# SyncE's transfers behind the landings of the row maxima, weights behind the second store of raw sums, in a gated cross-attention and expert kernel

**Trace summary.** How to read it: one execution, slowest core, us unless ns; L and a number is a source line. 1 busy time by engine, 2 the same in 40 slices (tenths; PEclk the granted TensorE clock), 3 DMA queues, 4 the chain that set the end, 5 groups by cost and what they waited for, 6 DMA issues and landing times.

```text
span 659.3 us, 13257 instructions
## 1 busy us (share of the span) xinstructions
PE 510.3 (77%) x3204; PEld 276.1 (42%) x3205; DVE 454.3 (69%) x1275; ACT 282.2 (43%) x674; POOL 259.2 (39%) x426
## 2 busy tenths in 40 slices
PE   0458777988778898888832799999999999999400
PEld 0134333444334444344311366665665655666200
DVE  3457567767657786777435487887887877888395
ACT  2136666656556665666720233333333333333100
POOL 7122234456546655554457022332332322332200
PEclk9999789889878987899975799999999999999855
DMA  4778788688777787887577222222332222321196
GB/s 113 196 186 223 220 242 231 175 228 240 198 201 216 193 224 204 236 217 204 175 229 220 64 80 90 84 78 77 86 89 77 80 82 83 91 87 51 55 349 234
DMA packets 97083, 105.57 MB, mean 160 GB/s; under 512 B 14585, under 2 KB 84240, under 8 KB 97040
## 3 DMA queue, kind: packets, MB, share of 16 engines
q1 hardware_dynamic: 88544, 87.34, 47.9%
q0 software_dynamic: 6864, 17.32, 7.8%
q10 hardware_dynamic: 1632, 0.39, 0.3%
HBM read 61.62 MB, written 44.97 MB: 162 GB/s over the span
## 4 chain that ended last, share of the span: by engine, by line
PE 52%; DMA 25%; DVE 5%; SPq 5%; issue 5%; POOL 4%; ACT 2%; DVEq 0%; ACTq 0%; POOLq 0%
PE bank L1009 20%; PE bank L1028 10%; DMA area<-mT 9%; PE bank L920 6%; PE bank L901 6%; DMA area<-in_ctx 4%; PE bank L932 4%; DMA xd<-pay,slots 3%; DVE xs L876 3%; PE bank L1019 2%; PE bank L1038 2%; DMA stacks<-work 2%; DMA area<-yd 2%; DMA area<-stacks 1%; POOL xd L502 1%
## 5 line engine op out<-in xcount | busy, mean ns | idle before, releaser
L735 DVE TENSOR_REDUCE mx<-bank 128x2 f32<-128x512 f32 x256 | 172.9, 685 | 86.7 <-PE bank L932 79.7
L582 ACT ACTIVATE work<-bank 128x512 f32<-128x512 f32 x256 | 149.4, 600 | 99.3 <-PE bank L920 98.1
L1009 PE MATMUL bank<-wgu,work 128*128 x316 | 151.7, 603 | 2.0 <-ACT work L652 1.5
L557 POOL DMA_INDIRECT yd<-work,idxc x79 | 77.3, 979 | 179.5 <-DVE work L859 175.9
L920 PE MATMUL bank<-area 128*128 128x256 bf16 x512 | 106.9, 294 | 47.4 <-DMA area<-mT 39.4
L932 PE MATMUL bank<-area 96*128 96x256 bf16 x512 | 109.8, 301 | 10.3 <-DMA area<-stacks 8.4
L901 PE MATMUL bank<-work 128*16 128x256 f32 x1024 | 87.6, 418 | 1.9 <-issue 1.1
L920 PEld LDWEIGHTS bank<-area 128*128 128x128 bf16 x512 | 34.1, 99 | 122.1 <-ACT work L582 56.5
L1028 PE MATMUL bank<-wdn,work 128*128 x316 | 81.6, 381 | 1.9 <-ACT work L664 1.9
L502 POOL DMA_INDIRECT xd<-pay,slots x64 | 64.6, 1009 | 26.8 <-DVE slots L716 14.3
L652 ACT COPY work<-bank 128x256 f32<-128x256 f32 x79 | 29.4, 372 | 103.3 <-PE bank L1019 103.3
(11 more groups left out here) (137 smaller groups left out, 522.3 us busy)
## 6 DMA issues: line engine op xcount, KB each, us to landing
area<-stacks SPq DMA_DIRECT2D x32, 384.0 KB, 6.0
work<-xd SPq DMA_DIRECT2D x79, 136.0 KB, 2.1
wgu<-in_L_ffn_gate_up_proj SPq DMA_DIRECT2D x16, 512.0 KB, 5.5
att_raw<-work SPq DMA_DIRECT2D x32, 256.0 KB
area<-yd SPq DMA_DIRECT2D x16, 512.0 KB, 8.1
stacks<-work SPq DMA_DIRECT2D x16, 384.0 KB, 4.0
stacks<-work SPq DMA_DIRECT2D x32, 192.0 KB, 4.3
area<-in_ctx SPq DMA_DIRECT2D x32, 128.0 KB, 7.1
```

The costliest lines, as they stand in the source:

```text
L557: nc.gpsimd.indirect_dma_start(out=yd, out_offset=IndexOnAxis(idxc[:, slot:slot + 1], 0), in_=ysb[:, slot], in_offset=None, bounds_check=T ...
L582: nc.scalar.activation(prob[:, j], ST[j % 2][:], ACT.Exp, scale=SCALE).then_inc(S["exp_ready"], 1)
L735: nc.vector.tensor_reduce(mx[:, b, 2 * j:2 * j + 2], S1[j % 2][:].rearrange("p (c l) -> p c l", c=2), AX.X, ALU.max).then_inc(S["max_ready ...
L1009: ins = nc.tensor.matmul(GU[slot % 2][:], xT[:, slot % 2, c * P:(c + 1) * P], wgu[:, e, c], start=(c == 0), stop=(c == HC - 1))
```

**Starting point.**

| | before |
|---|---|
| median of three runs | 665.53 us |
| profiled execution, its own time | 661.07 us |
| its span in the profile | 659.3 us |
| TensorE busy in matmuls | 510.3 us, 77% |
| VectorE busy | 454.3 us, 69% |
| ScalarE busy | 282.2 us, 43% |
| GpSimd busy | 259.2 us, 39% |
| chain of waits, share of DMA | 25% |
| chain of waits, `area<-mT` / `area<-in_ctx` / `area<-stacks` | 9% / 4% / 1% |
| mean granted clock of TensorE | 0.906 of full |

**Computes.**

```python
def xattn(q, k, v, gamma):                       # B x 64 x 256, h = 8, dq = 8
    qk = einsum('bhdq,bhdl->bhql', qh, kh) * scale
    sm = softmax(qk, axis=-1)
    return gamma * einsum('bhql,bhdl->bhdq', sm, vh).reshape(B, Dv, Lq)

def ffn(x, ...):                                 # T = 2048, H = D = 256, E = 16
    logits = x @ router_weight.T + router_bias
    top_val, top_idx = top_k(logits, 4)          # softmax over the four
    gate_up = einsum('th,ehd->etd', x, gate_up_proj) + gate_up_proj_bias
    gate, up = min(gate_up[..., ::2], 7), clip(gate_up[..., 1::2], -7, 7)
    out = einsum('etd,edh->eth', (up + 1) * gate * sigmoid(1.702 * gate), down_proj) + down_bias
    return (out * router_scores.T[:, :, None]).sum(axis=0)

x = x + tanh(g_xattn) * xattn(layernorm(x), ctx, ctx, gamma)
x = x + tanh(g_ffn) * ffn(layernorm(x), ...)
```

**Change tried.** In each step SyncE used to wait before the first store of raw sums (`att_raw<-work`) until the maxima of half 1 of the tile before had been copied to `mT`; now it waits until their transfer has landed. The weights used to be issued ahead of the second store of raw sums, as soon as the maxima of half 0 had been copied; now they are issued behind that store, once the transfer of those maxima has landed (with no wait for the first expert).

```diff
                 if s.on(1):
 
-                    sp.wait_ge(S["m_T_copied"], 2 * s.tile(0)[0])
+                    u, uh, r = s.tile(1)
+                    sp.wait_ge(mrow_in[2 * r + 1], 16 * (uh + 1))
                 sums_out(s, 0)
...
                 if t == NT:
                     slot_bias(0, 1)
-                if s.on(0):
-
-                    expert = s.tile(0)[0]
-                    if s.loop or expert > 0:
-                        sp.wait_ge(S["m_T_copied"], 2 * expert + 1)
-                    sp.dma_start(wgu[:, expert], gate_up[expert].rearrange("(c p) f -> p c f", p=P)).then_inc(S["w_in"], 16)
-                    sp.dma_start(wdn[:, expert], down[expert].rearrange("(c p) f -> p c f", p=P)).then_inc(S["w_in"], 16)
                 if t in range(4):
...
                     sp.dma_start(xd[E * REGION:ROWS], zpay[:]).then_inc(S["zero_in"], 16)
                 sums_out(s, 1)
+                if s.on(0):
+
+                    expert, half, r = s.tile(0)
+                    if expert > 0:
+                        sp.wait_ge(mrow_in[2 * r], 16 * (half + 1))
+                    sp.dma_start(wgu[:, expert], gate_up[expert].rearrange("(c p) f -> p c f", p=P)).then_inc(S["w_in"], 16)
+                    sp.dma_start(wdn[:, expert], down[expert].rearrange("(c p) f -> p c f", p=P)).then_inc(S["w_in"], 16)
                 if t in (1, 2, 3):
```

**Predicted.** It took the attention to be bound by transfers TensorE awaits at a step's start. Gains of about 1 us in 13 steps, a few up to 3, less 2 us in two or three, gave about 9 us: 657 us, range 642 to 676.

**Effect.** New time over old: 1.0245, so slower.

The changed kernel takes 673.40 us (median of four runs, 673.06 to 674.48), the kernel before 662.45 us in four runs (655.62 to 666.91). The ratio is 1.0245, 95% interval 1.0191 to 1.0298. The forecast was 657 us, and faster, in a range of 642 to 676 us. 673.40 us lies inside that range, but on the other side of the kernel before: the kernel got slower, which was given a chance of 0.25.

A forecast was written before the change was run, and what follows sets the result against it.

The forecast's parts named there:

- the standing still: SyncE, before the first store of raw sums, waits for the other half's maxima to land: about 2 us later than before.
- the read of the restacked tiles would take over as the wait: In steps waiting for maxima, the read would land near 191.0 us, the maxima before at 191.3; most gain lost.
- 13 steps at about 1 us gained where the read takes over: Attention steps where TensorE waits for the maxima: about 1 us gained in each, a few at up to 3.
- two or three read-bound steps: Attention steps where the chain of part stores and read back is already the wait: each about 2 us longer.
- the one that waited 4.0 us: Attention step shown: maxima transfer starts at 184.53 us, takes 6.77 us to land; TensorE idle for 4.0 of them.
- strongest counter-case: Delayed stores, reads and context loads become the wait in most of 16 steps, about 1 us each: about 680 us.
- The gain of the weights: Without 768 KB of weights in flight, maxima land in about 3.5 us; most of such a step's 4 us wait could go.

The follow-up runs named there:

- that control: The changed kernel with the split parts' stores ahead of the first wait, and that wait again for the copy to `mT`: 674.39 us, ratio 1.0159.

**Why the prediction was wrong.**

**The main cause.** SyncE's new wait before the first store of raw sums makes the kernel slower. With that wait alone the kernel took 676.3 us against 664.4 us before, a ratio of 1.0235, and TensorE waited 50.9 us for the read behind it where it had waited 8.4 us; with the moved weights alone it took 657.3 us; with both it took 673.4 us. SyncE issues in one fixed order, so while it stands still after the copy of the maxima (into `mT`) for the landing of a 12 KB transfer, the stores of the split parts and the read behind them stand still too, and TensorE needs that read to begin the next step.

**The mechanism was seen, and its reach was not.** The prediction named the standing still and put it at about 2 us: with the new wait alone, the first store came 2.8 us after the copy on average instead of 0.9 us, 1.9 us later, and in the changed kernel, where other transfers flew beside the maxima, 3.6 us, 2.7 us later. It also said that the read of the restacked tiles would take over as the wait. It did: TensorE's waits for it went from 8.4 to 25.9 us over the run, those for the maxima from 39.4 to 15.3 us.

**The step that failed** is the sum of gains and losses: "13 steps at about 1 us gained where the read takes over", less 2 us "in each of two or three read-bound steps". It judged the read's path against one step, the one that waited 4.0 us, which was the longest of its stretch, 20.7 us from copy to copy (176.6 to 197.3 us). Most others were shorter: from 121.5 to 307.4 us they took 18.0, 18.0, 19.1, 20.7, 19.4, 18.4, 20.1, 17.9, 17.7 and 16.5 us. The path through landing, part stores and read isn't a delay within a step, it closes on itself: in the changed kernel the turn from 184.4 to 204.6 us is 0.55 us for the copies, 2.18 for the landing, 2.23 for SyncE's issues, 4.21 for the part stores, 5.25 for the read and 5.7 for TensorE's half step, 20.2 us in all. A step of 20.7 us would lose nothing by a turn of that length, and one of 18 us would lose 2, by estimate; the turns are not all alike (16.7 to 22.5 us in the changed kernel). With the first wait alone the steps took 19.66 us on average against 18.65 us before, (338.1 - 33.3) / 31 x 2 against (323.5 - 34.5) / 31 x 2; with both halves 19.54 us. So the loss was to be had in most steps, where the prediction charged it to two or three: TensorE waited for the read in 13 steps with the first wait alone and in 8 in the changed kernel, in one before. The prediction's own strongest counter-case, the chain of stores and reads as the wait in most steps and each about 1 us longer, is close to what happened: 19.54 - 18.65 = 0.9 us, times 15.5 pairs of copies = 13.9 us.

**The gain of the weights was over-counted as well.** The estimate was that without 768 KB of weights beside them the maxima land in about 3.5 us and that this pays in most steps. The landing came out better than that: half 0's maxima, the ones that were late, landed in a median of 5.2 us before and 2.3 us in the changed kernel. That it pays did not hold. The waits for the maxima shrank to 10.5 us with the weights moved alone, 28.9 us less, but the kernel gained at most 7 us (664.4 to 657.3, an interval of the ratio of 0.9898 to 1.0005). The prediction did not charge the second wait: it holds back the context loads that SyncE issues behind the weights, for which ScalarE then waited 35.9 us in 60 to 320 us, against 8.3 us before. With the weights behind the second store but waiting only for the copy, those waits were 14.6 us and the kernel took 636.1 us, a ratio of 0.9617 (0.9512 to 0.9721). So the second wait costs 21 us (657.3 - 636.1), and what it was to protect did not need it: the maxima landed in 2.7 us without it. Even the kernel before shows this in one step: where the weights came 1.9 us after the copy (206.8 us, copy at 204.9), the maxima landed in 2.25 us, and in the eleven others, with the weights 0.3 to 0.9 us after it, in 4.4 to 6.8 us.

**What the two halves do together.** Put into that 636.1 us kernel, the first wait made it 665.7 us, 29.6 us more; beside the old place of the weights it cost 12.0 us by the medians (15.5 us by the ratio of 1.0235), and in the changed kernel 16.1 us. Without the first wait the three kernels lie 28 us apart (664.4, 657.3 and 636.1 us), with it 11 us (676.3, 673.4 and 665.7 us). This fits a loop that sets a pace: the faster kernel loses more. The pace isn't one fixed number, for the flights in the loop depend on what else is in flight.

**Which transfer behind the first wait.** With the raw sums stored before the landing, and only what follows kept behind it, the kernel took 671.2 us, 13.9 us more than with no such pause (657.3 us). So it is the transfers behind that store that must not stand there (`rdb`, the part stores, the loads of `den` and `nat`, the read), and not the raw sums. Not all of the cost runs through the read, though: TensorE's waits for it were 14.6 us there, and those for the maxima 22.8 us. With the part stores issued ahead of the wait the pause cost 1.4 us by the medians (675.8 against 674.4 us) and some 8 us by the two lower times of that control, which lie 9 us apart (an interval of the ratio of 0.9970 to 1.0348), and that order was slow by itself, since the stores then flew beside the maxima. How the cost divides between the part stores and the rest stays open. That the move of the weights by under a microsecond gains 28 us (25 us by the ratio of 0.9617) goes with the maxima getting in ahead of them: TensorE's waits for them fell by 29.5 us (39.4 to 9.9). Whether the raw sums that go ahead of the weights as well have a part in it wasn't tried apart.

The Trainium skill (DMA: Bandwidth & Descriptors, "Rules for kernel authors") advises to issue a transfer early and to "wait on its semaphore late". The rule is given for the overlap of a transfer with compute. The runs agree with it: each landing wait stood ahead of transfers that could have been issued, and the kernel was faster without it (664.4 against 676.3 us for the first, 636.1 against 657.3 us for the second).

**What to carry to other kernels.**

Before a wait is put into a queue that issues in a fixed order, list everything behind it up to the next step, and see whether any of it feeds the step in which the same wait comes again; if so, add up the whole turn and compare it with the typical step, not with the one that waits longest. To get a small urgent transfer out of the way of large ones, try first to let the large ones follow about a microsecond behind its issue, and not to await its landing. Waiting for the event after which the small one is issued isn't enough: the kernel before did that, the weights went out at the same moment as the maxima, and these landed in 5.2 us; with another store put in between they landed in 2.7 us. A wait that shrinks by 24 us is no gain until another row shows that nothing took its place.

**What the runs showed of the hardware.**

- The 12 KB transfer of the maxima landed in 2.2 us when SyncE stood still (2.16 to 2.28 us for half 1 in eleven of 13 turns with the first wait alone) and in 6.8 us at its worst from 82 to 308 us in the kernel before, with a 384 KB read issued 0.1 us ahead of it and 768 KB of weights behind it, their issues begun within 0.8 us. A lead of about a microsecond made the difference here: half 0's maxima landed in a median of 5.2 us with the weights mostly under 1 us after the copy, and in 2.7 us with the weights 1.16 us after it. The small transfer is issued from another engine's queue than the large ones, which did not keep it out of their way. The Trainium skill (DMA: Bandwidth & Descriptors, "Issuing engines are not separate DMA queues") says that transfers issued by any engine run on the same 16 DMA engines and interleave; these landings agree.
- The granted clock of TensorE was higher in the faster kernels. This view gives, for 60 to 320 us, busy us and counts of each engine, then the granted clock, DMA share and GB/s, first of the kernel before:

```profile
60.00:320.00 260.00, 216.51 (x1926) 105.67 (x1923) 184.29 (x498) 164.25 (x366) 130.49 (x252) 0.90 0.78 214
```

of the changed kernel:

```profile
60.00:320.00 260.00, 211.55 (x1790) 102.73 (x1789) 176.64 (x464) 153.75 (x344) 123.50 (x239) 0.86 0.74 204
```

and of the one with the weights behind the store and no wait for the landing:

```profile
60.00:320.00 260.00, 218.09 (x2026) 107.58 (x2022) 188.65 (x535) 173.10 (x385) 143.33 (x268) 0.94 0.83 233
```

The mean is 0.90, 0.86 and 0.94 of full speed (2.4 GHz) in profiled executions of 661, 674 and 637 us. After an idle time of 3.0 us at the start of a step (to 198.91 us in the changed kernel) a pair of products took 0.43 us, twice the 0.22 us of the pairs at 180.57 us, so it ran at the lower level, 1.2 GHz. After the idle time before, of 3.0 us too (to 179.91 us), the first pairs still took 0.22 us, and those from 181.35 us on 0.43 us. The half step from 198.91 us, from its first product to the copy at 204.60 us, took 5.7 us; one whose first microsecond or so ran at the higher level took 4.6 us (177.71 to 182.30, with the first wait alone). So a wait at the head of a step can be paid again in the half step after it, which lies in the loop.
